# Setup put into the timetable, keys expanded from PSUM by VectorE, reciprocal deviation on ScalarE, and a new timetable

## The diff under test

- The setup on DVE becomes four steps (`sua`, `suc`, `su2`, `su3`) with hours of their own, and PE and ACT no longer wait for all of it. The first group's input is loaded third and not fourth, the next three groups' inputs follow at once and not each on its own after the other, and the expert weights `we2` are loaded before the mask. The one-hot rows are made and handed over in five parts, and ACT instead of DVE copies the products out. The bias tiles of a group come in two halves with a signal each.
- The factor 0.5 moves from `we2` and `be2` into `ii`, so `we2` is no longer rescaled.
- The reciprocal deviation: POOL's addition of epsilon and DVE's reciprocal go; ACT computes exp(-ln(sd + eps)) with two more activations.
- The keys: ACT's copy `kt` out of PSUM and POOL's `keB` go; DVE makes both halves of `kexp` straight from PSUM, with the scale folded into `headmask`.
- All hours are new, and the useless products are placed anew (83 of them stand in the first 100 us before the change).

```diff
-        "headmask": (p[:, None] % 32 // HD == np.arange(HEADS // 2)),
+        "headmask": (p[:, None] % 32 // HD == np.arange(HEADS // 2)) / WSCALE,
...
-    dve="""pos1 wcen eb st1 mv1 z keA ve sb0 sb1 sb2 sb3 mx0 mx1 mx2 mx3 rc on x1 st2 mv2 z2 z2l st30 st31 mv3 t stu mvu u ul kvss kvr kvn Gs
-           mixd0 mixd1 mixd2 mixd3""",
-    act="""w1hi zh zt qs kt exp pt0 pt1 pt2 pt3 os ot z2h z2t ge0 ge1 hnt0 hnt1 uh uts sq sl sd""",
-    pool="""w1lo bi r1 pw1 mm1 zl keB sub0 sub1 sub2 sub3 r2 pw2 x1b r3 pw3 ru pwu tu kse""",
+    dve="""sua suc su2 su3 wcen eb st1 mv1 z keA keB ve sb0 sb1 sb2 sb3 mx0 mx1 mx2 mx3 rc on x1 st2 mv2 z2 z2l st30 st31 mv3 t stu
+           mvu u ul kvss kvn Gs mixd0 mixd1 mixd2 mixd3""",
+    act="""pos1 w1hi zh zt qs exp pt0 pt1 pt2 pt3 os ot z2h z2t ge0 ge1 hnt0 hnt1 uh uts sq sl sd sn sr""",
+    pool="""w1lo bi0 bi1 r1 pw1 mm1 zl sub0 sub1 sub2 sub3 r2 pw2 x1b r3 pw3 ru pwu tu""",
...
-    hot: 2014
...
-    G: 14056 15277 16888 17774 19825 21839 23641 24689 26975 30555 32955 35032 37177 41141 43616 45172 50245 50912
...
-    mixp0: 24934 45461 66294 87102
...
-    sto: 31005 32292 34626 36808 40431 42957 45099 48327 51286 55242 58088 60893 63518 65921 68880 72218 74585 76225
...
-        78363 82416 84199 86463 87426 90317 91333 92093 93809 94745 96056 97330 98600 99650
...
+    hot: 1916
...
+    G: 12890 13304 15333 16231 18002 19839 21479 22681 25406 29990 30650 33654 35849 39123 41540 43271 48380 48976
...
+    mixp0: 22868 43506 63251 84302
...
+        75679 79274 81129 83626 84569 86864 88165 89645 91014 92282 93331 94617 95884 96929
...
 AWAKE = """
-    G: 3x4
     comb: 31x17
-    fc10: 4x3 8x2
-    fc2: 0x4 1x6 4x2 8x4
-    hT0: 0x7 1x2 2x5 5x6
-    hT1: 8x2
-    k: 0x6 6x2 9x2
-    kv: 6x4
+    fc10: 8x4
+    fc2: 0x4
+    hT0: 0x7 4x2
+    kv: 4x2 5x4 6x1
     logit: 24x4
-    oT: 4x1 7x4
-    onT: 0x6 1x12 2x6 3x7
-    pT0: 0x2 1x3
-    proj: 1x2 3x4
-    s00: 1x11 5x11 10x2 11x3
-    s10: 8x4
-    v: 2x3
-    xnT: 24x7
-    z2T: 1x1 6x2 7x6 8x2
-    zT: 2x10 3x10
+    oT: 1x4 2x4
+    onT: 1x2 2x4 7x6
+    pT0: 1x5 2x3 3x4 4x2
+    proj: 3x4
+    q: 0x6 4x1 5x1 6x6
+    s00: 1x3 10x3
+    s10: 3x8 10x4
+    v: 9x1
+    xnT: 24x4
+    z2T: 0x4 8x7
+    zT: 0x7 1x4 3x6 12x5
...
-        holder = {b: (-1e9 + b, None) for b in range(len(ps))}
+        holder = {b: (-1e9 + b, None if b < 5 else ("setup_read", 0, 0)) for b in range(len(ps))}
...
             sp.dma_start(cs[:, :], cst).then_inc(weights_in, 16)
             sp.dma_start(packed[:, :], wts).then_inc(weights_in, 16)
+            sp.dma_start(xg[:, 0:1, :], x[0:1, :, 0:GT, :].rearrange("o p t c -> p o (t c)")).then_inc(x_in, 16)
             sp.dma_start(relb, rel.partition_broadcast(128)).then_inc(rel_in, 16)
-            sp.dma_start(xg[:, 0:1, :], x[0:1, :, 0:GT, :].rearrange("o p t c -> p o (t c)")).then_inc(x_in, 16)
             for half in range(2):
                 sp.dma_start(w1raw[C * half:C * (half + 1), :], w1).then_inc(experts_in, 16)
+            sp.wait_ge(x_in, 16)
+            sp.dma_start(xg[:, 1:XBUF, :], x[0:1, :, GT:XBUF * GT, :].rearrange("o p (j t) c -> p (o j) (t c)", t=GT)).then_inc(x_in, 16)
+            sp.dma_start(we2[:, :, :], w2).then_inc(experts_in, 16)
+            sp.dma_start(brb[:, :], brow.partition_broadcast(TOK)).then_inc(experts_in, 16)
 
             sp.wait_ge(cleared, 1)
             for w in range(2):
                 sp.dma_start(mask_sb[w * C:w * C + WA, 0:TILES * WA].rearrange("q (p k) -> q p k", k=WA),
                              amask.rearrange("(p w) q k -> w q p k", w=2)[w]).then_inc(mask_in, 16)
-            sp.dma_start(we2[:, :, :], w2).then_inc(experts_in, 16)
-            sp.dma_start(brb[:, :], brow.partition_broadcast(TOK)).then_inc(experts_in, 16)
 
             def load_x(g):
-                if g.n == 0:
-                    return
-                sp.wait_ge(x_in, 16 * g.n)
+                sp.wait_ge(x_in, 16 * max(2, g.n - XBUF + 2))
...
-            pe.wait_ge(setup_dve, 3)
 
             def positions(g):
 
-                pe.wait_ge(setup_dve, 2)
                 for part, picks in enumerate(PICKS):
...
+            def setup_rows(g):
+                for n in range(2):
+                    dve.tensor_scalar(lnd[n], ones[0:C, :], vecs[:, 2 * n + 1:2 * n + 2], vecs[:, 2 * n:2 * n + 1], ALU.mult, ALU.subtract)
+                dve.memset(minus, -1.0)
+                for h in range(2):
+                    last = dve.tensor_scalar(ln3bb[:, h, :], ones[:, 0:TOK], vec3[:, 2 + h:3 + h], None, ALU.mult)
...
+            def setup_tables(g):
...
+                dve.tensor_scalar(ii[0:C, :], ident[0:C, 0:C], 0.5, None, ALU.mult)
+                dve.tensor_scalar(ii[C:2 * C, :], ident[C:2 * C, C:2 * C], 0.5, None, ALU.mult)
...
+                dve.tensor_scalar(lng64, lng2, WSCALE, None, ALU.mult).then_inc(folded, 1)
+
+            def setup_hot(g):
+                dve.wait_ge(rel_in, 16)
+                dve.wait_ge(folded, 1)
+                for picks in PICKS:
+                    for h in range(2):
+                        last = dve.tensor_scalar(hot[h][:, picks], relb[:, picks], k("row")[:, h:h + 1], None, ALU.is_equal)
+                    last.then_inc(S["hot_ready"], 1)
+
+            def setup_weights(g):
+                dve.wait_ge(setup_pe, 1)
+                dve.scalar_tensor_tensor(out=wkv, in0=wkv, scalar=WSCALE, in1=pO[:, 0:2 * C], op0=ALU.mult, op1=ALU.add).then_inc(setup_own, 1)
...
+                dve.wait_ge(setup_pe, 2)
+                dve.tensor_copy(fc2bias[:, :], pA[0:TOK, 0:C]).then_inc(S["setup_read"], 1)
+                for h in range(2):
+                    last = dve.tensor_scalar(wf2[:, h, :], wf2[:, h, :], vec3[:, h:h + 1], None, ALU.mult)
+                last.then_inc(setup_dve, 1)
...
             def expert_biases(g):
                 now(dve, "offsets_psum", g)
-                dve.tensor_scalar(we2[:, :, :].rearrange("p b c -> p (b c)"), we2[:, :, :].rearrange("p b c -> p (b c)"),
-                                  0.5, None, ALU.mult)
                 dve.tensor_scalar(brb[:, :], brb[:, :], WSCALE, None, ALU.mult)
                 dve.tensor_tensor(be1, bank("eoff", g)[:, 0:2 * NE], be1, ALU.add).then_inc(S["experts_ready"], 1)
...
-            def expand_keys(g):
-                now(dve, "score_psum", g, -1, 0)
-                now(dve, "kT_ready", g)
-                dve.tensor_tensor(kexp[:, 0:2, :].rearrange("p t (h k) -> p t h k", k=WA),
-                                  kt[:, 0:2, :].unsqueeze(2).to_broadcast([128, 2, HEADS // 2, WA]),
+            def expand_keys(g, pair):
+                now(dve, "score_psum", g, -1, pair)
+                now(dve, "k_psum", g)
+                dve.tensor_tensor(kexp[:, 2 * pair:2 * pair + 2, :].rearrange("p t (h k) -> p t h k", k=WA),
+                                  bank("k", g)[:, 2 * pair * WA:2 * (pair + 1) * WA].rearrange("p (t k) -> p t k", k=WA).unsqueeze(2)
+                                  .to_broadcast([128, 2, HEADS // 2, WA]),
                                   k("headmask").unsqueeze(1).unsqueeze(3).to_broadcast([128, 2, HEADS // 2, WA]), ALU.mult)\
-                    .then_inc(S["kexp_dve"], 1)
+                    .then_inc(S["kexp_ready"], 1)
 
             def expand_values(g):
...
             def add_bias(g, i):
                 now(dve, "prob_ready", g, -1)
                 if g.n < GROUPS:
-                    now(dve, "bias_ready", g)
+                    now(dve, "bias_ready", g, 0, i // 2)
...
             def kv(g):
-                now(dve, "kv_ready", g, -1)
+                now(dve, "kv_log", g, -1)
                 now(dve, "kv_square", g)
                 dve.tensor_reduce(kvss[:, :], kvsq[:, :, :], AX, ALU.add).then_inc(S["kv_ss"], 1)
-
-            def deviation_recip(g):
-                now(dve, "kv_se", g)
-                dve.reciprocal(kvss[:, :], kvsd[:, :]).then_inc(S["kv_r"], 1)
 
             def scale_kv(g):
                 now(dve, "g_psum", g, -1)
                 now(dve, "kv_r", g)
                 dve.tensor_tensor(kvn[:, :, 0:C].rearrange("p t (h d) -> p t h d", d=LD),
                                   bank("kv", g)[0:TOK, :].rearrange("p (t h d) -> p t h d", h=LH, d=LD),
-                                  kvss[:, :].rearrange("p (t h) -> p t h", h=LH).unsqueeze(3)
+                                  kvinv[:, :].rearrange("p (t h) -> p t h", h=LH).unsqueeze(3)
                                   .to_broadcast([TOK, 2 * GT, LH, LD]), ALU.mult).then_inc(S["kv_ready"], 1)
 
             def add_G(g):
...
-            def expand_keys(g):
-                now(pool, "score_psum", g, -1, 1)
-                now(pool, "kT_ready", g)
-                pool.tensor_tensor(kexp[:, 2:4, :].rearrange("p t (h k) -> p t h k", k=WA),
-                                   kt[:, 2:4, :].unsqueeze(2).to_broadcast([128, 2, HEADS // 2, WA]),
```

(139 more changed lines are left out.)

808 lines of the change are left out of this document (393 added, 415 removed).

## What the kernel has to compute

```python
x_from_conv_stage = L0(x)         # x: (32, 56, 56, 64), 4 images to a core
def L0(x):                             # windowed attention, 7x7 windows, 8 heads of 8 channels
    y = ln(x); win = windows(roll(y, -3))
    q, k, v = split(win @ qkv_w.T + qkv_b)
    attn = softmax((q * HEAD_DIM ** -0.5) @ k.T + rpb_table[rel_index] + attn_mask)
    x = x + roll(merge((attn @ v) @ proj_w.T + proj_b), 3)
    h = ln(gelu(ln(x) @ fc1_w.T + fc1_b))
    return x + h @ fc2_w.T + fc2_b

def L1_attn(x):                        # linear attention, 16 heads of 4 channels, over all 3136 tokens
    q, k, v = split(x @ W_qkv.T + b_qkv)
    k = (k - mean(k)) / (std(k, ddof=1) + 1e-5)     # over the 4 channels of a head; v likewise
    v = (v - mean(v)) / (std(v, ddof=1) + 1e-5)
    ret = q @ (k.T @ v / HW) + x
    return gelu(ret @ W_proj.T + b_proj) + x

def L1_ffn(x):                         # 8 experts of 64 -> 256 -> 64, the two best of a token are mixed
    weights, top = top2(softmax(x @ Wr + br))
    return sum(weights * (gelu(ln(x) @ W1[e] + b1[e]) @ W2[e] + b2[e]) for e in top)

t = t + L1_attn(ln(t))                 # t = x_from_conv_stage as tokens of an image
t = t + L1_ffn(ln(t))
```

## Baseline

| | |
|---|---|
| median of 3 runs | 1051.23 us (1046.08 to 1087.44) |
| the profiled execution's own time | 1046.25 us |
| its span on the slowest core (core 7) | 1044.5 us |
| spans of the 8 cores | 1036.5 to 1044.5 us |
| mean granted TensorE clock | 0.957 to 0.964 |

### Its profile

The page is one execution under the profiler, slowest core; times in us unless marked ns, Lnnn a source line. Parts: engine busy times, 40 slices in busy tenths (PEclk is TensorE's granted clock), DMA queues, the critical chain, the costliest instruction groups (busy, mean ns, idle before and its releaser), DMA issues.

```text
span 1044.5 us, 30312 instructions; the slowest of 8 cores (1036.5 to 1044.5 us)
## 1 busy us (share of the span) xinstructions
PE 925.9 (89%) x10045; PEld 605.4 (58%) x10045; DVE 861.5 (82%) x3375; ACT 728.9 (70%) x1453; POOL 659.4 (63%) x1134
## 2 busy tenths in 40 slices
PE   5877878887879999899889898899899999999998
PEld 2666666665636666566556565665556665554444
DVE  4869889999878899989778899899879898676642
ACT  0334565764687888787776878778777888966774
POOL 2887656675675567657736676576665665556532
PEclk9688989998899999999998999999999999999999
DMA  7000000000012101111110111101120112112321
GB/s 178 18 5 5 10 5 6 10 6 5 6 42 65 43 10 37 41 45 37 41 28 15 44 40 43 36 14 39 39 69 11 37 33 72 36 37 71 103 71 45
DMA packets 31078, 39.13 MB, mean 37 GB/s; under 512 B 7364, under 2 KB 30404, under 8 KB 30660
## 3 DMA queue, kind: packets, MB, share of 16 engines
q1 hardware_dynamic: 30924, 37.19, 13.6%
HBM read 33.49 MB, written 3.69 MB: 36 GB/s over the span
## 4 chain that ended last, share of the span: by engine, by line
PE 39%; DVE 26%; issue 9%; ACT 7%; DMA 7%; POOL 2%; SPq 1%; DVEq 0%; POOLq 0%; ACTq 0%
PE ps L1096 11%; PE ps L1086 9%; DMA gb<-gates 4%; PE ps L1005 3%; PE ps L928 2%; DVE z L1235 2%; DVE sc L1271 2%; DVE u L1235 2%; ACT ht L1796 2%; DVE z L1247 2%; PE ps L939 2%; DVE mx L1276 2%; DVE xn L1403 2%; DVE st L1319 2%; ACT L1652 2%
## 5 line engine op out<-in xcount | busy, mean ns | idle before, releaser
L1796 ACT ACTIVATE ht<-ps,packed 128x392 f32<-128x392 f32 x512 | 268.0, 592 | 53.0 <-PE ps L1086 26.7
L1096 PE MATMUL ps<-ht,we 128*64 128x392 f32 x1024 | 196.6, 506 | 4.6 <-ACT ht L1796 3.5
L1086 PE MATMUL ps<-xs,we_hi 128*128 128x392 f16 x512 | 169.6, 331 | 10.8 <-ACT ht L1796 4.8
L1086 PE MATMUL ps<-xs,we_lo 128*128 128x392 f16 x512 | 168.3, 329 | 0.0
L1559 POOL TENSOR_TENSOR sc<-sc,mx 113x392 f32<-113x392 f32 x128 | 108.6, 864 | 50.5 <-DVE mx L1276 49.8
L1459 DVE SCALAR_TENSOR_TENSOR yg<-ps,packed,gb 128x392 f32<-128x392 f32 x128 | 77.3, 619 | 41.1 <-PE ps L1096 23.0
L1096 PEld LDWEIGHTS ps<-ht,we 128*64 128x64 f32 x1024 | 64.4, 136 | 76.9 <-issue 55.4
L1531 POOL TENSOR_TENSOR rs<-ve,cs 98x4 f32<-98x4 f32 x96 | 99.5, 1037 | 12.0 <-POOL ve L1525 0.2
L1652 ACT ACT_TABLE_LOAD x68 | 87.2, 1283 | 24.2 <-DVE packed L1194 18.9
L1086 PEld LDWEIGHTS ps<-xs,we_hi 128*128 128x128 f16 x512 | 50.5, 99 | 73.3 <-ACT ht L1796 20.3
L1525 POOL TENSOR_TENSOR ve<-mv,cs 98x4 f32<-98x4 f32 x96 | 21.7, 226 | 90.8 <-DVE mv L1229 89.9
(11 more groups left out here) (207 smaller groups left out, 2297.2 us busy)
## 6 DMA issues: line engine op xcount, KB each, us to landing
gb<-gates SPq DMA_DIRECT2D x128, 196.0 KB, 3.9
xg<-in_x SPq DMA_DIRECT2D x32, 98.0 KB
out_y<-yo SPq DMA_DIRECT2D x32, 98.0 KB
bias<-in_rel SPq DMA_DIRECT2D x1, 1200.5 KB, 11.0
bias<-in_w SPq DMA_DIRECT2D x2, 512.0 KB
packed<-in_wts SPq DMA_DIRECT2D x1, 871.5 KB, 7.0
gb<-in_amask SPq DMA_DIRECT2D x2, 300.1 KB
we<-in_w SPq DMA_DIRECT2D x1, 512.0 KB
```

What stands on the lines that cost most here:

```text
L1086: last = pe.matmul(bank(f"in{b}", g)[:, 0:GTOK], we1[half][:, 128 * b:128 * (b + 1)], xs[:, g.j % 2, :], start=(half == 0), stop=(half == 1))
L1096: last = pe.matmul(bank(f"out{p}", g)[C * e:C * (e + 1), 0:GTOK], we2[:, b, :], ht[:, b % 8, :], start=(h == 0), stop=(h == 1), skip_group ...
L1796: act.activation(ht[:, b % 8, :], bank(f"in{b}", g)[:, 0:GTOK], ACT.Gelu, bias=be1[:, b:b + 1], scale=1.0 / WSCALE).then_inc(S["h_ready"], 1)
```

## Measured

Run time went up by 0.51%.

| | before | after |
|---|---|---|
| median of 20 runs | 1049.85 us | 1056.45 us |
| ratio, after to before | | 1.0051, 95% interval 1.0029 to 1.0072 |
| spans of the 8 cores | 1036.5 to 1044.5 us | 1042.6 to 1052.2 us |
| mean granted TensorE clock | 0.957 to 0.964 | 0.947 to 0.954 |

The account below looks back on a forecast made before the run. VectorE was taken as the limit while the first eight fronts run alone, later VectorE and TensorE both near full. Gains of 8 + 8 + 6 = 22 us took 1046 to 1051 us to about 1026 us, range 1008 to 1044 us.

Parts of the forecast that it names:

- the setup: Start of the kernel: the timetable moves the first `G` from 140.6 to 128.9 us; 8 us of gain counted.
- VectorE's relief: VectorE loses about 12 us of work (reciprocal leaves, second key half comes); 8 us counted as gain on the path.
- better order later: Later in the kernel: 6 us gain, about a third of what the hours promise beyond the first `G` and VectorE's work.
- the risk: 200 us of fronts alone: clock at 0.80, not 0.91, adds some 20 us to TensorE; end at 1055 us.

## Review

### Why the prediction was wrong

The forecast was 1026 us, from a sum of 22 us of gain; measured were 1056.45 us and a ratio of 1.0051. The mechanisms of gain exist, and a loss of some 20 us stood beside them that the sum did not have. Without that loss the kernel took 1034.05 us, a gain of 16 us and not 22. Two terms of the sum erred against each other in it, the setup (too much) and VectorE's relief (too little), so its nearness to the forecast is in part luck.

**The main cause: a half of the gates asked for too late.** Each group's gates are written to memory and read back spread over 64 partitions, in two halves of two transfers. In 23 of 32 groups the new hours ask for the half of outputs 2 and 3 first. The outputs are weighted in the order 0 to 3, so VectorE waits for the second pair of transfers, about 2 us longer where it has nothing else to do (7.9 and not 6.0 us from the copy of the gates to the first weighted output of the ninth group). VectorE takes its steps in the order of the timetable, its wait holds a PSUM bank, TensorE waits behind it (18.3 us in all between 300 and 900 us, before 7.4), and the granted clock falls. With only the order of these issues put back the same kernel took 1034.05 us, 0.9847 of the kernel before; VectorE's wait for the transfer fell from 38.6 to 11.9 us, TensorE's for VectorE there from 18.3 to 6.8 us, and the mean granted clock rose from 0.950 to 0.961 (means of the cores). With the two halves exchanged in the kernel before, in 26 groups, and nothing else, it took 1085.0 us, 1.0308 of it. So the exchange cost 2.0% here (1.0051 to 0.9847), and without it the whole change brings 1.5%.

**The failed step: the order was counted as a gain only.** The prediction gave "better order later" a gain of 6 us and no way to cost anything but through the clock at the start. It called these 6 us a third of what the hours promised beyond the first `G` and VectorE's work; by its own figures (27.2 us in all, 11.7 by the first `G`, 8 for VectorE) 7.5 us were left, so they were most of it. Measured was a loss: from the mark at which the sums `G` of the first image are complete (VectorE's step `mix`) to that of the last image the kernel after lost 18.5 us against the kernel before (means of the cores: 14.8 ahead, then 3.7 behind), and with the halves in order it gained 4.6 us there, VectorE's relief included. The hours are what the source plans, not what the chip does: in both timetables the first weighted output stands as little as 3.46 us behind the issue of its half, whether or not the other half is asked for ahead of it, and a difference of 0.12 us in them decides which half comes 2 us later. The two rows of hours for the returning gates were in the diff, with their order turned round, and were not read. The page before already showed that path on the chain: transfers of the gates had 4% of the span.

**The setup, counted 8 us, brought nothing at the first score.** That first product of queries and expanded keys starts at 42.4 us in the mean of the cores, before at 42.6. The rows from which TensorE folds the weights were made behind the tables, so its first product moved from 9.4 to 13.9 us on the profiled cores. With these rows first again, in the kernel with the gates in order, TensorE's first product on core 0 moved from 13.0 to 9.4 us and its first score from 42.8 to 38.0 us, though the kernel's time (0.9827 and 0.9847 of the kernel before, with overlapping intervals) did not show it. That the chip ran ahead of the old hours there was seen rightly, and the 8 us were still too many.

**VectorE's relief was undercounted, in size and in worth.** Counted were 12 us less work, 8 of them on the path. It lost 47 us. The reciprocal's 30 us are as forecast. The keys cost 12.0 us and not 17.8 (33.6 us for 64 expansions against 21.6 for 32): from PSUM one took 552 ns, as forecast from the median of 556 ns out of SBUF, but the mean out of SBUF had been 676 ns. Most of the rest stands in the normalizations: the first took 393 ns and not 458 for one tile, the second 357 and not 432, the third 346 and not 389. GpSimd does less beside them now, and with its half of the keys put back they took 421, 368 and 362 ns (394, 351 and 345 without), so a part of the difference is shown to hang on GpSimd's expansions. Another 4 us went in the setup: the scaling of an 8-column tile was recorded with 4.62 us where it began together with a GpSimd pass of 3.81 us, and with 0.54 us where it began near the end of that pass. The Trainium skill, "SBUF — State Buffer", section "Who interferes with whom", says that a VectorE instruction with two SBUF inputs contends with one of GpSimd that reads SBUF, and that against one in a 2-port mode, which `tensor_scalar` can enter, whichever of the two engines issues first keeps the shared ports for its whole instruction; by that rule the expansions from PSUM are free of it, and the run with both halves out of SBUF agrees (1355 ns in the mean against 552 ns). As to worth, in the kernel with the gates in order (1034.05 us) and the reciprocal put back on VectorE and GpSimd the time was 1072.17 us, 38 us more for 30.0 us of work on VectorE, and with the keys put back 1064.78 us, some 30 us more. The `mix` of the first image then started at 260.5 and 265.6 us and not at 250.8, so each was most or all of the gain of the fronts that run alone (264.7 before). In a fixed order that was made without these steps they cost as much or more than their work, though VectorE is busy for only 79% of the span. The clock has a share in it: at its lower level a core stood for 127 and 118 us, without them for 80.

**The clock was named as the risk, at the wrong place.** The forecast feared it while the first fronts run alone, for want of products without use. There it was 0.93, before 0.91, from 100 to 200 us. It fell from 500 to 700 us (0.95, before 0.97) and from 700 to 900 us (0.97, before 1.00), where TensorE stood behind the waiting outputs; with the two issues in order it was 0.98 and 0.99. The clock records show two levels, and at the lower one, 1.2 GHz, a core stood for 105 us of the whole run, against 84 us before and 80 us with the halves in order (means of the cores); the difference lies behind 250 us: 54, 28 and 29 us. On all cores of the kernel after it fell at 611 to 618 us, with 1.4 to 1.8 us of waiting for weighted outputs in TensorE's last 10 us; with the halves in order it did not fall between 600 and 650 us on any core. The Trainium skill, "TensorE: Matmul & The Clock Gate", section "HAM oscillation — how this bites in real kernels", describes waits for transfers after which the engine starts again at half rate; the fall and the return of the clock here agree with it in kind, with VectorE between the transfer and TensorE.

What stays open: how much of the 2.0% is the waiting itself and how much the clock behind it, as no run held the one and changed the other (25 us less at half speed are worth at most 12 of the 22 us, an estimate); what it costs that the new hours plan a longer trip of the gates (it takes 9.6 us with the halves in order, before 8.0); and what the keys and the reciprocal are worth at hours made for the old arrangement.

### What to carry to other kernels

When issues go out in order on one queue, ask first for what is used first: two hours that lie 0.12 us apart in a plan moved a landing by 2 us and the kernel by 2%. When a timetable is made anew, compare not only its end but the order of every pair of steps on each queue, the transfers' too, and look for the first consumer of each. And a gain at the start is not a gain at the end: 14.8 us won by the time the first image's sums were complete were gone by the last image's, so marks along the way say more than the total.

### What the runs showed of the hardware that I had not expected

- Four transfers issued back to back on one queue take about 0.6 us each to issue, and the pairs land about 2 us apart (5.2 and 6.3, then 7.4 and 8.3 us after the source was ready).
- The recorded time of a VectorE instruction can hold waiting: with both inputs in SBUF and a GpSimd expansion beside it, the same expansion has a median of 567 ns and a longest of 6978 ns. The 82% busy of VectorE before was less work than it looked: its normalizations became 11 to 17% shorter with the change (458 to 393, 432 to 357 and 389 to 346 ns), and 5 to 7% longer again (394 to 421, 351 to 368 and 345 to 362 ns) when GpSimd's half of the key expansions came back.
- A pair of transfers that lands 2 us later, in 26 groups, made the kernel before 32 us slower, about 1.2 us for each, though every engine had idle time; the clock is part of it (106 us at its lower level, not 84).
